# Graph network kernel: two transposed tiles share a PSUM bank and one copy, with the products three tiles behind

### What does this kernel compute?

```python
msg_in = jnp.concatenate([edge_emb, sender_emb, receiver_emb], axis=-1)
h = jax.nn.silu(msg_in @ W1_msg + b1_msg)
edge_messages = h @ W2_msg + b2_msg
node_messages = _segment_mean(edge_messages, receivers, node_emb.shape[0])
...
src_vec = jnp.concatenate([node_feature[node_i], stf], axis=1)
seg_sum = jax.ops.segment_sum(src_vec, node_i, num_segments=N)
```

### Which lines change?

The transposes of an even tile fill the first half of a bank and those of the odd tile after it the second half. One ScalarE instruction copies the whole bank, 1024 bf16 columns, into one of two double buffers, so `tcopy` has the same size. The semaphores for transposed and copied tiles count pairs, and TensorE waits for a copy only at even tiles. The products run three tiles behind the transposes instead of two, and the destination sums twelve instead of eleven.

```diff
--- before.py
+++ after.py
@@ -56,12 +56,12 @@
 NCB = TB // CH
 RG = 8
 RO = 5
-RT = 4
+RT = 2
 AHEAD = 5
 CUT = 3
 SRC_LAG = 3
-PROD_LAG = 2
-LAG = 2 * CH + 1
+PROD_LAG = 3
+LAG = 2 * CH + 2
 GPB = -(-NB // 2)
 JG = 5
 T2 = T + T % 2
@@ -367,11 +367,11 @@
         mask_ready = count("mask_ready", U)
         keys_packed = count("keys_packed", NCH)
         oh_ready = count("oh_ready", NCH, credit=NCH)
-        copied = count("copied", TI, credit=4)
+        copied = count("copied", TI // 2, credit=4)
         h_raw = count("h_raw", NCH, credit=4)
         h_ready = count("h_ready", NCH)
         rest_h = count("rest_h", NCH)
-        trans = count("trans", TI, credit=CH * RG)
+        trans = count("trans", TI // 2, credit=CH * RG // 2)
         pre_done = count("pre_done", NCH, credit=NCH)
         sums_ready = count("sums_ready", NU)
         sums_taken = count("sums_taken", NU, credit=2)
@@ -419,7 +419,7 @@
             hrest = sb("hrest", [P, RO, CH, D], c=c1)
             hlow = sb("hlow", [P, RO, CH, D], BF16, c=c1)
             oh = sb("oh", [P, RO, 2, P, CH], BF16, c=c1)
-            tcopy = sb("tcopy", [P, RT, 4 * P], BF16, c=c1)
+            tcopy = sb("tcopy", [P, RT, 2, 4 * P], BF16, c=c1)
 
             def halves(v, h):
                 return v.bitcast(BF16).rearrange("p r k (f b) -> p r k f b", b=2)[:, :, :, :, h]
@@ -548,7 +548,7 @@
                         if cc == 0:
                             for r in range(DP):
                                 hold(sp, scattered[r], s, i, 2 * (body + 1) * 16 * PIECES[r][1])
-                        hold(sp, trans, s, i, CH * (c - RG) + CH + SRC_LAG + 1)
+                        hold(sp, trans, s, i, (CH * (c - RG) + CH + SRC_LAG + 2) // 2)
                         sp.dma_start(xin_w[:, c % RG, :, :].rearrange("p k f -> p (k f)"),
                                      dealt[body % U][0:P * TB, :].rearrange("(p t) w -> p (t w)", t=TB)
                                      [:, cc * CH * ROWW:(cc + 1) * CH * ROWW]).then_inc(x_loaded[c % RG].sem, 16)
@@ -704,9 +704,11 @@
                         for t in {"head": range(0, CUT * CH), "loop": range(CUT * CH, TI + CUT * CH),
                                   "tail": range(CUT * CH, TI)}[part]:
                             c, k = t // CH, t % CH
-                            wait(act, trans, s, i, t + 1)
-                            act.activation(tcopy[:, t % RT, :], tb[t % 2][:, 0:2 * P].bitcast(BF16), ACT.Copy)\
-                                .then_inc(copied.sem, 1)
+                            if t % 2:
+                                n = t // 2
+                                wait(act, trans, s, i, n + 1)
+                                act.activation(tcopy[:, n % RT, :, :].rearrange("p h f -> p (h f)"), tb[n % 2][:, :].bitcast(BF16),
+                                               ACT.Copy).then_inc(copied.sem, 1)
                             if k == PROD_LAG - 1 and c > 0:
                                 activations(s, i, c - 1)
                             for late, copy in ((2, edge_keys), (1, middle)):
@@ -774,8 +776,9 @@
                             wait(pe, h_raw, s, i, c - 1)
                         if b == 0:
                             wait(pe, xdw_ready[u % U][q], s, i, 16 * (u // U + 1))
-                        wait(pe, copied, s, i, t + 1)
-                        tc = tcopy[:, t % RT, :]
+                        if t % 2 == 0:
+                            wait(pe, copied, s, i, t // 2 + 1)
+                        tc = tcopy[:, t // 2 % RT, t % 2, :]
                         for a in range(PARTS):
                             senders = xdw[:, u % U, q, 1, a, :] if b == SELF else table[:, b, a, :]
                             pe.matmul(o, tc[:, 0:P], senders, start=(a == 0), stop=False)
@@ -853,13 +856,16 @@
                                 if k == 0:
                                     wait(pe, oh_ready, s, i, c + 1)
                                     wait(pe, x_loaded[c % RG], s, i, 16 * (c // RG + 1))
-                                wait(pe, copied, s, i, t - 1)
-                                tt = tb[t % 2][:, 0:2 * P].bitcast(BF16)
+                                if t % 2 == 0:
+                                    wait(pe, copied, s, i, t // 2 - 1)
+                                tt = tb[t // 2 % 2][:, t % 2 * 2 * P:(t % 2 + 1) * 2 * P].bitcast(BF16)
                                 for m in range(2):
                                     pe.transpose(tt[:, m * P:(m + 1) * P], oh[:, c % RO, m, :, k], ident_b[:, :])
                                 row = xin[:, c % RG, k, :]
                                 pe.transpose(tt[:, 2 * P:3 * P], row[:, 0:2 * D], ident_b[:, :])
-                                pe.transpose(tt[:, 3 * P:4 * P], row[:, 2 * W:2 * W + 2 * D], ident_b[:, :]).then_inc(trans.sem, 1)
+                                last = pe.transpose(tt[:, 3 * P:4 * P], row[:, 2 * W:2 * W + 2 * D], ident_b[:, :])
+                                if t % 2:
+                                    last.then_inc(trans.sem, 1)
                             if SRC_LAG <= t and (not last_pass or t < TI + SRC_LAG):
                                 (self_sum if tile_at(t - SRC_LAG)[1] == SELF else src_sum_tile)(i, t - SRC_LAG, last_pass)
                             if PROD_LAG <= t and (not last_pass or t < TI + PROD_LAG):
```

### Where does the old version spend its time?

The page is one execution under the profiler, slowest core; times in us unless marked ns, Lnnn a source line. Parts: engine busy times, 40 slices in busy tenths (PEclk is TensorE's granted clock), DMA queues, the critical chain, the costliest instruction groups (busy, mean ns, idle before and its releaser), DMA issues. The chain is left out here.

```text
span 4770.4 us, 196787 instructions
## 1 busy us (share of the span) xinstructions
PE 4069.7 (85%) x79206; PEld 3983.0 (83%) x79206; DVE 3575.3 (75%) x5789; ACT 2685.8 (56%) x4626; POOL 2118.7 (44%) x1851
## 2 busy tenths in 40 slices
PE   3279898999989898989899999989985599999975
PEld 3169898989989898989898989989984589898874
DVE  3678787878878787878787878878544678788765
ACT  0146565656666565656565656656651277776650
POOL 0376565655656566656565665656502200000001
PEclk9889999999999999999999999999995699999985
DMA  9478676776767777767676776767731100000012
GB/s 395 169 257 282 233 251 230 253 256 228 255 231 261 246 260 240 253 236 256 235 246 236 250 259 227 255 231 260 232 99 43 26 10 10 10 9 10 10 24 62
DMA packets 474391, 899.43 MB, mean 189 GB/s; under 512 B 112759, under 2 KB 352161, under 8 KB 471137
## 3 DMA queue, kind: packets, MB, share of 16 engines
q1 hardware_dynamic: 368033, 599.93, 37.2%
q0 software_dynamic: 100368, 255.41, 16.5%
q10 hardware_dynamic: 5104, 31.08, 1.6%
HBM read 575.18 MB, written 311.10 MB: 186 GB/s over the span
## 5 line engine op out<-in xcount | busy, mean ns | idle before, releaser
L640 POOL DMA_INDIRECT dealt_dram<-dense,idx x1612 | 1883.6, 1168 | 1301.2 <-issue 1094.1
L708 ACT ACTIVATE tcopy<-bank 128x512 bf16<-128x512 bf16 x2600 | 1533.7, 598 | 1176.0 <-PE bank L862 1156.2
L841 PE MATMUL bank<-xin,oh 128*128 128x194 bf16 x7644 | 1085.8, 250 | 22.0 <-issue 17.8
L786 PE MATMUL bank<-wa_parts,tcopy 128*128 128x64 bf16 x15600 | 890.9, 194 | 21.5 <-issue 21.5
L859 PE MATMUL bank<-ident_b,oh 128*128 128x128 bf16 x5200 | 753.7, 227 | 108.8 <-issue 70.8
L1847 ACT ACTIVATE n_adj<-bank 128x512 bf16<-128x512 f32 x1040 | 593.9, 597 | 260.1 <-PE bank L1863 260.0
L841 PEld LDWEIGHTS bank<-xin,oh 128*128 128x128 bf16 x7644 | 681.2, 118 | 28.3 <-issue 21.9
L986 DVE TENSOR_TENSOR oh<-keys,iota_slot 128x1280 bf16<-128x1280 bf16 x520 | 497.3, 956 | 261.0 <-PE bank L809 249.5
L781 PE MATMUL bank<-table,tcopy 128*128 128x64 bf16 x7644 | 647.4, 193 | 35.5 <-issue 35.4
L783 PE MATMUL bank<-xdw,tcopy 128*128 128x64 bf16 x7800 | 659.8, 194 | 6.5 <-issue 6.4
L786 PEld LDWEIGHTS bank<-wa_parts,tcopy 128*128 128x128 bf16 x15600 | 641.5, 99 | 22.8 <-issue 22.5
(11 more groups left out here) (235 smaller groups left out, 8415.7 us busy)
## 6 DMA issues: line engine op xcount, KB each, us to landing
xin<-dealt_dram SPq DMA_DIRECT2D x520, 730.0 KB
dense<-edges SPq DMA_DIRECT2D x153, 768.0 KB
dense<-edges SPq DMA_DIRECT2D x51, 672.0 KB
dealt_dram<-src_sum ACTq DMA_DIRECT2D x8, 3650.0 KB, 59.8
dealt_dram<-dense,idx POOLq DMA_INDIRECT x1612
acc_dram<-dwin POOLq DMA_DIRECT2D x54, 129.0 KB
acc_dram<-src_sum SPq DMA_DIRECT2D x5, 1290.0 KB, 53.1
acc_dram<-xwin POOLq DMA_DIRECT2D x52, 97.0 KB
```

The lines of the kernel that those rows point to most:

```text
L640: pool.indirect_dma_start(out=dealt[body % U], in_=dense[:, r, j, :], in_offset=None, out_offset=bass.IndirectOffsetOnAxis(ap=idx[:, body ...
L708: act.activation(tcopy[:, t % RT, :], tb[t % 2][:, 0:2 * P].bitcast(BF16), ACT.Copy)\
L786: last = pe.matmul(o, tc[:, (2 + h) * P:(3 + h) * P], wa_parts[:, h, a, :], start=False, stop=(h == 1 and a == PARTS - 1))
L841: last = pe.matmul(sbk[use % 2][:, b % 2 * W:b % 2 * W + n], oh[:, c % RO, 0, :, k], edge_part(t, a, n), start=(q == 0 and a == 0), stop=( ...
```

### How fast was the old version?

| | us |
|---|---|
| median of 3 runs (4773.12 to 4777.43) | 4775.94 |
| the profiled execution's own time | 4772.03 |
| its span | 4770.4 |
| TensorE matmul busy | 4069.7 (85%) |
| VectorE busy | 3575.3 (75%) |
| ScalarE busy | 2685.8 (56%) |
| GpSimd busy | 2118.7 (44%) |
| tile copies on ScalarE, 2600 of 598 ns | 1533.7 |
| TensorE busy from 2000 to 2400 us | 366.35 of 400 |
| VectorE busy from 2000 to 2400 us | 313.68 of 400 |
| ScalarE busy from 2000 to 2400 us | 244.88 of 400 |

### Faster or slower?

Slower: a run takes 1.4% more time than it did.

The kernel became slower: 4835.93 us (median of 4 runs, 4832.76 to 4846.65) against 4774.53 us before (median of 4 runs, 4767.7 to 4777.43). The ratio is 1.0135, with a 95% interval of 1.0115 to 1.0154. The forecast was 4757 us.

The account below looks back on a forecast made before the run. TensorE was taken to set the time of the edge sweep. Of its 28.8 us of waits for copies about 10 would stay, a gain near 19 us, giving 4757 us, with 4733 to 4788 in 8 of 10 cases.

Parts of the forecast that it names:

- VectorE gets the one-hot buffers 0.96 us later: Edge sweep, VectorE: destination sums one tile later free the one-hot buffers 0.96 us later.
- h was late for little: Edge sweep, VectorE: its low parts of h are late for only 14.6 us in the kernel before.
- their deadline moves too: Edge sweep, VectorE: the deadline of its low parts of h moves along with the destination sums.
- The waits in front of the transposes: TensorE's waits for ScalarE's copies before transposes: 28.8 us in 82 waits, all that the change can give back.
- The copy of 1024 columns: ScalarE's copy of a pair of tiles: estimated at 1.0 us instead of 1.2 us for two copies.
- the copy of middle parts: ScalarE: this 1909 ns copy holds up the 598 ns tile copies behind it and so causes TensorE's waits.
- the pairing by itself moves the waits to the products: TensorE: transposes' room grows to about 1.6 us, products' is about 1.1 us, so remaining waits come at the products.
- About 10 us were to stay in front of the products: TensorE before the products: about 10 of the 28.8 us of waits for copies stay, as short waits.
- The strongest way to the other side: Products: about 200 middle copies each make them wait 0.3 us, 60 us lost for 28.8 gained, about 4807 us.

### Why was the prediction wrong?

**The main cause.** The destination sums were moved from eleven to twelve tiles behind the transposes. They are the last readers of a one-hot buffer, and VectorE, which executes in order, waits for that buffer before it makes the next one-hot matrices; behind them in its stream are the additions that empty TensorE's two banks of source sums. That one number, put alone into the kernel before, made it 4897.2 us instead of 4774.6 us; taken back alone in the changed kernel, it gave 4691.9 us instead of 4835.9 us. TensorE's wait for the additions went from 0.5 to 101.3 us, VectorE's wait for the buffers from 233.6 to 434.8 us. With eight one-hot buffers instead of five and the sums still twelve behind, the changed kernel took 4663.3 us, while the same buffers in the kernel before changed its time by only 7 us, to 4767.7 us.

**The step that failed.** I wrote that VectorE gets the one-hot buffers 0.96 us later, that h was late for little, "and their deadline moves too". The deadline of h does move with the destination sums. The deadline of the source sums does not: they stay three tiles behind the transposes. I followed one consumer of the delayed engine and not the others in its stream. Their room could be read from the trace: around the dense matmuls of the kernel before, the addition ended 0.52 us (median of 197) before TensorE's next source sums, less than the 0.96 us of delay at 112 of the 197 places. In the changed kernel the step from the dense matmuls to the next source sums, 82 ns in the median before, became 818 ns (197 such steps), and the step from the transposes to a prefix sum went from 56 to 547.5 ns (48 steps). A step of TensorE's stream is also not always 0.96 us: in one case of the changed kernel (at 1682 us), the tile whose destination sums VectorE waited for held the 14 prefix matmuls as well, and VectorE came to the addition 1.6 us later against TensorE's dense matmuls than in a case of the same work before.

**The gain was mis-sized.** I expected 19 us, all from shorter waits for copies. Pairs and later products together, with the destination sums left alone, gave 82.7 us. Two terms were too small. The waits in front of the transposes, 28.8 us by the profile's idle times, were 58.5 us from start to start, and with pairs and later products alone 19.6 us were left, nearly all in 11 stops of 1.5 to 2.9 us that belong to the other term; in the measured kernel nothing was left. The profile counts idle time only from the modelled end of the matmul before, about 0.2 us after its start, whereas the engine could have started the next one 40 ns after it. The Trainium skill says so in Perfetto Trace Analysis, section Tensor Engine Instruction: the end of a TensorE instruction is estimated from its size, not observed. This trace agrees: the destination sums have 205 ns each and follow one another 39 ns apart. The other term, 39.0 us of stops inside groups of matmuls, I did not count at all. Those of over 0.2 us (83.9 us in ten passes before, 55.4 us then) are waits of TensorE for its own code (last section), so that part of the 82.7 us does not come from the copies.

**What was right, and what was luck.** The copy of 1024 columns was put at 1.0 us and took 1022 ns. The waits for copies were put down to the copy of middle parts, and 81 of the 82 waits before did follow one. These waits in front of the transposes went away. That the pairing by itself moves the waits to the products was right as well: with the pairs but the products only two tiles behind, the time from start to start lost in front of the products was 152.9 us and the gain was gone (4776.6 us).

About 10 us were to stay in front of the products, and 12.9 us did by the profile's idle times, 20.8 us from start to start. That this number fits is luck. All 24 waits follow a middle copy that itself started about 0.7 us late, because ScalarE waited for VectorE; in ScalarE's waits of the changed kernel from 300 to 3450 us:

```profile
ACT dense L683 <- DVE drest L1006: 16.7, 24, 0.7
```

With the destination sums back at eleven tiles and the rest of the change in place, TensorE has no such wait in its list, and 2.6 us were lost in front of the products, as before the change (2.4 us). So these waits came with the late VectorE and not with the pairs.

**The strongest way to the other side** gave 4807 us, by products that wait for late pairs. The side was right and the way wrong: that wait was 12.9 us.

**The sum.** The later destination sums alone cost 122.6 us; pairs and later products alone gain 82.7 us; together that would be 39.9 us, and 61.4 us were measured. The other 21.5 us are of the interplay, which no run takes apart. In the times from start to start, what does not add up lies most of all in the stops inside groups: the later sums alone took 21.5 us off them, pairs and later products alone 39.0 us, and both together only 18.4 us.

**What is open.** Products three tiles behind, alone, gave 36.9 us, though the waits for copies stayed (34.7 us by the profile). That gain lies mostly in the short stops inside groups, 124.3 us before and 79.6 us then. Why code comes late less often when the products run one tile later is not shown, and no run separates this from what the deeper pipeline itself gives.

### What carries over to other kernels?

When a stage of a software pipeline is moved back, list the buffers whose last reader it is, find the engine that waits for them, and then check the deadlines of everything behind that wait in the engine's stream, not only of what the moved stage itself needs. An engine that is a quarter idle can still have only half a microsecond of room at some places, as VectorE had here at the dense tiles. A deeper pipeline is paid for in buffers: with enough of them (eight for the one-hot matrices instead of five) the same change turned from 1.35% slower to 2.25% faster.

### What did the runs show of the hardware that was not expected?

TensorE's stops inside groups of matmuls come at the same places of the program in each pass of the loop. In ten full passes of the kernel before, stops of over 0.2 us come to 83.9 us, nearly all at seven places that are hit in eight to ten of the passes. The places, counted in matmuls from the start of a pass, are 17, 1237, 2700, 2823, 3188, 3677 and 4653: their distances are 10, 12, 1, 3, 4 and 8 times about 122. With the products three behind alone the places move to 28, 2834, 3201, 3445, 3689 and 4664, again multiples of about 122 apart. In that way counted, ten passes lost 83.9 us before, 55.9 us after and 10.1 us with the pairs alone, though the matmuls are the same. Stops in the same grid of about 122 matmuls also fall between two groups, where this count leaves them out: 19.8 us in front of source sums before, and 20.1 us in front of a transpose with the pairs alone.

The trace of before records 166417 instructions of TensorE for 79206 matmuls, 2.10 for each, so 122 matmuls are about 256 instructions. The Trainium skill gives, in Advanced Engine Details and Errata, section ISA Cache, a line of 256 instructions for the engine's instruction cache. The distances agree with it. Counted in recorded instructions instead of matmuls they do so to the instruction: in the ten full passes of each of the eight kernels, all stops of over 0.2 us inside groups, 474 together, lie at multiples of 256 instructions from each other, give or take one.

The trace also shows the loads of code. The kernel before has, besides its own transfers, a DMA queue (packets, MB, share of 16 engines):

```profile
q8 instruction: 702, 11.50, 1.0%
```

Each packet has 16 KB, and 41 or 42 of them come in each pass of some 10000 recorded TensorE instructions. All 474 stops ended 1.17 to 1.65 us after the end of such a packet, 1.40 us in the median; of 8000 matmuls taken at random, 7% start that long after one. At the multiples of 256 where TensorE does not stop, the packet had mostly ended earlier, 2.6 to 3.5 us before (medians of the eight kernels). So these stops are waits for code that came late. Why it comes late at some places and not at others is not shown.

For the reader of such experiments it means that some tens of us between two kernels of this kind (about 1%) can come from when their code is loaded. The main cause above does not hang on it: with the stops between groups, ten passes lost 103.7 us in the kernel before and 86.0 us with the destination sums alone twelve behind, which took 122.6 us longer.
